# Attention scores in shared PSUM rings: row scores in two double banks, column scores in three single ones

### What does this kernel compute?

```python
def block(x, gamma, beta, wq, bq, wk, bk, wv, bv, wo, bo):     # x: (8, 128, 1024)
    h = group_norm(x, 32 groups) * gamma + beta
    q, k, v = wq @ h + bq, wk @ h + bk, wv @ h + bv
    w = softmax(q.T @ k / sqrt(channels of a head))           # per head, 1024 x 1024
    return x + wo @ (w @ v) + bo
```

### What does the change do?

Row scores take two slots of two banks each, so that a pair is one handover and one reduction over 128x1024. Column scores keep three banks. The bank `misc` is gone: small products that ScalarE reads (K0, K1, Q0, Q1, the transposed maxima) take a turn in the ring of the column scores, those that VectorE reads (averages, values, output) a turn in the ring of the row scores, values and output in one piece of 1024 columns. TensorE's order in a group becomes column pair, products with the values, column pair, both row pairs, small products. GpSimd takes over the normalisation of `h` and the leading parts of q and k. `places` numbers the turns of both rings.

```diff
-        s_ps = [psum(f"s_ps{i}", [P, HALF]) for i in range(BANKS)]
-        st_ps = [psum(f"st_ps{i}", [P, HALF]) for i in range(BANKS)]
+        s_ps = [psum(f"s_ps{i}", [P, 2, HALF]) for i in range(ROW_SLOTS)]
+        st_ps = [psum(f"st_ps{i}", [P, HALF]) for i in range(COLUMN_BANKS)]
         pv_ps = psum("pv", [P, HALF])
-        misc = psum("misc", [P, HALF])
...
+    def places(last):
+        columns, rows = {}, {}
+        for s in range(4):
+            for k in range(GROUPS):
+                for j in range(QUAD):
+                    columns[s, k, j] = len(columns)
+                if (k in FOR_ACT if s % 2 == 0 else k in (MAX1, MAX0)) and not (last and s == 3 and k == MAX0):
+                    columns[s, k, "other"] = len(columns)
+                for c in range(2):
+                    if not (last and s == 3 and k + LEAD >= GROUPS):
+                        rows[s, k, c] = len(rows)
+                if s % 2 == 0 and k in (AVG, V, O):
+                    rows[s, k, "other"] = len(rows)
+        return columns, rows
...
             def coefficients(u):
-                pool.sem_inc(scale_ready, 1)
+                nc.gpsimd.tensor_scalar(h[:, :], x_in[:, :], co[:, 2:3], co[:, 3:4], ALU.mult, ALU.add).then_inc(h_ready, 1)
             def split(n, which):
                 pool.wait_ge(evacuated, n)
-                split_parts(nc.gpsimd, own, which)
+                own.done(nc.gpsimd.tensor_copy(parts[which][:, 0, :], full[which][:, :]))
+                own.done(nc.gpsimd.tensor_tensor(parts[which][:, 1, :], full[which][:, :], parts[which][:, 0, :].bitcast(F32),
+                                                 ALU.subtract))
...
             def maximum(n, slot, pair, c):
-                for r in range(2):
-                    dve.wait_ge(scores_ready, n + r + offset + 1)
-                    reduce = nc.vector.tensor_reduce(half_nmax[:, c, column:column + 1], s_ps[bank(n + r)][:, :],
-                                                     AX.X, ALU.max, negate=True)
+                dve.wait_ge(rows_ready, n)
+                reduce = nc.vector.tensor_reduce(half_nmax[:, c, th, :, pair % MP], s_ps[slot][:, :, :],
+                                                 AX.X, ALU.max, negate=True)
...
-                        for r in range(2):
-                            n = STEP * s + 4 * k + 2 * c + r
-                            pe.wait_ge(max_done, last_in_bank(n) + 1 + 4)
-                            row_scores(n, ms // 2 % 2, ms % 2, pair, c, r)
+                        n = rows[s, k, c]
+                        pe.wait_ge(rows_done, n + 1)
+                        row_scores(n % ROW_SLOTS, ms // 2 % 2, ms % 2, pair, c)
...
                         column_scores(k, 0)
-                        scores_ahead(k, 0)
-                        column_scores(k, 1)
                         if not (first and s == 0 and k == 0):
                             products(k - 1)
+                        column_scores(k, 1)
+                        scores_ahead(k, 0)
                         scores_ahead(k, 1)
-                        in_shared_bank(k)
+                        if (s, k, "other") in columns:
+                            for_act(k)
+                        if (s, k, "other") in rows:
+                            for_dve(k)
```

More of the change, by code:

```diff
@@ L109, in many_heads, with freed @@
     LEAD = 12
-    AVG, K0, K1, MAX1, Q0, Q1, V0, V1, MAX0, O0, O1 = 0, 3, 4, 5, 6, 7, 8, 11, 13, 14, 15
+    AVG, K0, K1, MAX1, Q0, Q1, V, MAX0, O = 0, 3, 4, 5, 6, 7, 8, 13, 14
+    FOR_ACT = (K0, K1, MAX1, Q0, Q1, MAX0)
     STATS = 8
     PAIRS = 2 * B // 2
-    BANKS = 3
-    STEP = 2 * UNITS
+    COLUMN_BANKS = 3
+    ROW_SLOTS = 2
     CONSTS = 6
[L119 to L125, removed]
+    def places(last):
[12 more added lines that the diff above has]
+        return columns, rows
+    COLUMNS, ROWS_USED = (len(order) for order in places(False))
+    def freed(n):
+        same = [m for m in range(-COLUMN_BANKS, n) if (m if m >= 0 else m + COLUMNS) % COLUMN_BANKS == n % COLUMN_BANKS]
+        return same[-1] + 1 + COLUMN_BANKS
     ctx = ExitStack()
@@ L151, in many_heads @@
         y = sb("y", [P, T])
-        half_nmax = sb("half_nmax", [P, 2, UNITS])
+        half_nmax = sb("half_nmax", [P, 2, 2, 2, MP])
         nmax = sb("nmax", [P, UNITS])
         nrest = sb("nrest", [P, MH])
+        idle = sb("idle", [P, 2])
         nparts = [sb(f"nparts{i}", [P, 2, MAX_PARTS, MP], BF16) for i in range(2)]
@@ L370, in _ @@
             pool.sem_inc(coef_ready, -1)
+            split(1, "k")
+            split(2, "q")
+            pool.sem_inc(evacuated, -2)
             split_max(1, 0)
@@ L390, in body @@
                 if not last:
+                    pool.sem_inc(parts_free, -2)
                     pool.sem_inc(evacuated, -4)
@@ L427, in coefficients, with values @@
                 nc.vector.tensor_scalar(co[:, 1:2], co[:, 0:1], -1.0, eps, ALU.mult, ALU.add).then_inc(coef_ready, 1)
-            def values(n, par, c, of_next=False):
-                dve.wait_ge(misc_for_dve, n)
+            def values(n, slot, par, of_next=False):
+                dve.wait_ge(rows_ready, n)
                 if of_next:
[L432 to L442, removed]
+                    return nc.vector.tensor_tensor(
+                        full["v"][:, :].rearrange("p (s c) -> p s c", s=TILES),
+                        s_ps[slot][:, :, :].rearrange("p a (s c) -> p (a s) c", c=P),
+                        kept["value_weights"][:, P:2 * P].rearrange("p (a c) -> p a c", a=1).to_broadcast([P, TILES, P]),
+                        ALU.add)
+                return nc.vector.tensor_tensor(
+                    vT[par][:, :, :, 0:CH],
+                    s_ps[slot][:, :, :].rearrange("p a (s h c) -> p (a s) h c", h=HEADS, c=CH),
+                    bvb[:, :].rearrange("p (a h c) -> p a h c", a=1, h=HEADS).to_broadcast([P, TILES, HEADS, CH]),
+                    ALU.add)
             def invert(n):
@@ L457, in maximum, with output @@
-            def maximum(n, pair, c, offset=0):
-                th = pair // MP
-                for r in range(2):
-                    column = th * MH + r * MP + pair % MP
-                    dve.wait_ge(scores_ready, n + r + offset + 1)
-                    reduce = nc.vector.tensor_reduce(half_nmax[:, c, column:column + 1], s_ps[bank(n + r)][:, :],
-                                                     AX.X, ALU.max, negate=True)
[L465 to L472, removed]
+            def output(n, slot, nothing=False):
+                dve.wait_ge(rows_ready, n)
+                if nothing:
+                    own.done(nc.vector.tensor_copy(idle[:, :], s_ps[slot][:, 0, 0:2]))
+                else:
+                    own.done(nc.vector.scalar_tensor_tensor(
+                        out=y[:, :], in0=s_ps[slot][:, :, :].rearrange("p a t -> p (a t)"), scalar=wo[:, P:P + 1],
+                        in1=x_res[:, :], op0=ALU.add, op1=ALU.add))
+                dve.sem_inc(rows_done, 1)
+                dve.sem_inc(y_ready, 2)
@@ new lines, in maximum @@
+            def maximum(n, slot, pair, c):
+                th = pair // MP
+                dve.wait_ge(rows_ready, n)
+                reduce = nc.vector.tensor_reduce(half_nmax[:, c, th, :, pair % MP], s_ps[slot][:, :, :],
+                                                 AX.X, ALU.max, negate=True)
+                if pair % MP != MP - 1 or c == 0:
+                    reduce.then_inc(rows_done, 1)
+                else:
+                    own.done(reduce)
+                    dve.sem_inc(rows_done, 1)
+                    nc.vector.tensor_tensor(nmax[:, th * MH:(th + 1) * MH].rearrange("p (r m) -> p r m", r=2),
+                                            half_nmax[:, 0, th, :, :], half_nmax[:, 1, th, :, :],
+                                            ALU.min).then_inc(nmax_ready, 1)
@@ L476, in _ @@
                 statistics(part)
[L477 to L487, removed]
+            coefficients(1, 0)
+            own.done(values(2, 1, 0))
+            dve.sem_inc(rows_done, 1)
             dve.sem_inc(y_ready, 1)
-            dve.sem_inc(misc_for_dve, -3)
             for pair in range(LEAD):
                 for c in range(2):
-                    maximum(4 * (pair - LEAD) + 2 * c, pair, c, 4 * LEAD)
-            dve.sem_inc(scores_ready, -4 * LEAD)
+                    maximum(2 * pair + c + 3, c, pair, c)
+            dve.sem_inc(rows_ready, -(2 + 2 * LEAD))
             dve.wait_ge(g_in, 2)
@@ L500, in body @@
             def body(first=False, last=False):
+                _, order = places(last)
                 for s in range(4):
                     u = s // 2
-                    no_output = first and u == 0
                     for k in range(GROUPS):
[L505 to L519, removed]
+                        if s % 2 == 0 and k == 5:
+                            if first and u == 0:
+                                dve.sem_inc(den_ready, 1)
```

(145 more changed lines are left out.)

200 lines of the change are left out of this document (50 added, 150 removed).

### What did one profiled run look like?

The page is one execution under the profiler, slowest core; times in us unless marked ns, Lnnn a source line. Parts: engine busy times, 40 slices in busy tenths (PEclk is TensorE's granted clock), DMA queues, the critical chain, the costliest instruction groups (busy, mean ns, idle before and its releaser), DMA issues. The chain is left out here.

```text
span 2512.8 us, 34220 instructions
## 1 busy us (share of the span) xinstructions
PE 2274.7 (91%) x11776; PEld 1093.3 (44%) x11776; DVE 1809.0 (72%) x3172; ACT 1721.5 (69%) x3107; POOL 401.3 (16%) x631
## 2 busy tenths in 40 slices
PE   2989898989999998989898989999897999999999
PEld 1333333333333333333333333333332788888887
DVE  1787878767784778687658767787871777777776
ACT  1377667657764676676547656766665888888887
POOL 3001010101101010101010101101001333333331
PEclk9999999989995899899869989999996999999999
DMA  7144251505333242516041505245110111111111
GB/s 142 14 58 62 40 88 28 87 25 79 53 50 57 46 61 42 72 34 95 18 60 41 87 16 87 41 61 70 37 35 27 53 62 61 52 45 55 61 48 45
DMA packets 63695, 137.64 MB, mean 55 GB/s; under 512 B 14880, under 2 KB 26272, under 8 KB 63392
## 3 DMA queue, kind: packets, MB, share of 16 engines
q1 hardware_dynamic: 60064, 133.90, 29.0%
q10 hardware_dynamic: 3456, 1.57, 0.4%
HBM read 57.31 MB, written 22.02 MB: 32 GB/s over the span
## 5 line engine op out<-in xcount | busy, mean ns | idle before, releaser
L463 DVE TENSOR_REDUCE h_half_nmax<-h_s_ps 128x1 f32<-128x512 f32 x2048 | 1287.8, 684 | 464.4 <-PE h_s_ps L705 451.5
L618 ACT ACTIVATE h_probs<-h_st_ps 128x512 f32<-128x512 f32 x2048 | 1086.4, 600 | 472.9 <-PE h_st_ps L842 468.5
L842 PE MATMUL h_st_ps<-h_qrep,h_krep 51*128 51x512 f32 x2048 | 699.7, 474 | 88.8 <-ACT h_probs L618 57.1
L705 PE MATMUL h_s_ps<-h_krep,h_qrep 48*128 48x512 f32 x2048 | 680.7, 495 | 106.9 <-DVE h_half_nmax L463 83.8
L705 PEld LDWEIGHTS h_s_ps<-h_krep,h_qrep 48*128 48x128 f32 x2048 | 281.4, 195 | 738.1 <-DVE h_half_nmax L463 633.1
L696 PE MATMUL h_pv<-h_probs,h_vT 128*32 128x512 f32 x4096 | 587.4, 648 | 0.0
L842 PEld LDWEIGHTS h_st_ps<-h_qrep,h_krep 51*128 51x128 f32 x2048 | 303.7, 195 | 321.7 <-ACT h_probs L618 202.6
L1364 PE MATMUL o_s<-o_k,o_q 128*128 128x512 f32 x768 | 224.5, 428 | 8.4 <-DVE o_q L1185 5.8
L1364 PE MATMUL o_pv<-o_pT,o_vT 128*128 128x512 f32 x768 | 208.1, 406 | 0.8 <-ACTq L1291 0.8
L1179 DVE TENSOR_TENSOR o_pT<-o_t,o_pT 128x512 fp32r<-128x512 f32 x256 | 164.5, 685 | 47.4 <-ACT o_pT L1316 44.9
L360 POOL TENSOR_SCALAR h_nparts<-h_nmax 128x16 bf16<-128x16 f32 x64 | 16.4, 256 | 1135.2 <-DVE h_nmax L471 1135.2
(11 more groups left out here) (108 smaller groups left out, 1255.5 us busy)
## 6 DMA issues: line engine op xcount, KB each, us to landing
h_krep<-h_kp SPq DMA_DIRECT2D x96, 256.0 KB, 9.3
h_qrep<-h_qp SPq DMA_DIRECT2D x192, 128.0 KB, 12.3
x_res<-out_dram SPq DMA_DIRECT2D x32, 512.0 KB, 3.4
num<-av SPq DMA_DIRECT2D x128, 64.0 KB
rrep<-rden_dram SPq DMA_DIRECT2D x16, 512.0 KB
out_dram<-o_y SPq DMA_DIRECT2D x16, 512.0 KB
h_x_in<-out_dram SPq DMA_DIRECT2D x15, 512.0 KB, 3.4
out_dram<-h_y SPq DMA_DIRECT2D x15, 512.0 KB, 2.7
```

The costliest lines, as they stand in the source:

```text
L463: reduce = nc.vector.tensor_reduce(half_nmax[:, c, column:column + 1], s_ps[bank(n + r)][:, :], AX.X, ALU.max, negate=True)
L618: nc.scalar.activation(probs[g % 2][:, j, :], st_ps[bank(n)][:, :], ACT.Exp, scale=1.0 / CH ** 0.5).then_inc(exp_done, 1)
L705: nc.tensor.matmul(s_ps[bank(n)][:, :], qrep[par][rows, th, m, tile * P:(tile + 1) * P], krep[par][rows, m, c * HALF:(c + 1) * HALF], star ...
L842: nc.tensor.matmul(st_ps[bank(n)][:, :], krep[par][rows, quad * 2 + m, st * P:(st + 1) * P], qrep[par][rows, th, quad * 2 + m, :], start=T ...
```

### How fast was the old version?

| | |
|---|---|
| median of 3 runs | 2512.8 us (2506.13 to 2544.38) |
| profiled execution, its own time | 2514.53 us |
| its span in the trace | 2512.8 us |
| mean granted TensorE clock | 0.948 |
| TensorE / VectorE / ScalarE / GpSimd busy | 91% / 72% / 69% / 16% |

### What happened to the run time?

The edit saved 3.6% of the run time.

The changed kernel took 2422.28 us (median of 4, 2413.91 to 2429.16) against 2515.79 us before (median of 4): ratio 0.9639, 95% interval 0.9588 to 0.969. It is faster by 93 us where 225 us were forecast. The mean granted clock was 0.933 (0.948 before), but the trace of before has no clock record for its first 109 us, whose matmuls ran at the low level too (products with the values of 1.93 us), so these two means can't be set against each other. In the eight-head stage alone it was 0.94 in both (windows 110:1900 before, 110:1812 after).

The account below looks back on a forecast made before the run. No engine was full; a ring of waits through an exponential bound each group. Saving 0.49 us in 512 groups gives 250 us, less 25 us for prologue and projections: 225 us, forecast 2290 us, range 2210 to 2400.

Parts of the forecast that it names:

- The loop after the change: Eight-head stage, plain group: products with the values 1.00, second column pair to reader 0.53, two exponentials 1.11, handover 0.10: 2.74 us.
- A group loses 0.49 us, 512 of them 250 us: Eight-head stage: a plain group falls from 3.23 to 2.74 us, which over 512 groups saves 250 us.
- What bounds the kernel before: Eight-head stage: a ring of waits; the fourth column product, on three banks, waits for an exponential, 0.42 us idle.
- Small products cost what they did: Eight-head stage: small products' cost unchanged; projection matmuls holding up the score rings share a 25 us deduction with the prologue.
- The start-up costs time: Prologue: longer splits on GpSimd cost time, within the 25 us deduction shared with projections in the rings.
- Density alone does not lower the clock: TensorE's clock: denser work alone seems not to lower it; the second stage held 1.00 at 554 of 562 us busy.
- the rival: Eight-head stage: low clock for a quarter of groups adds 365 us, ending near 2650 us; slower by over 2% given 0.05.

### Why was the prediction right in direction and wrong in size?

**The main cause of the measured gain is that in each of 512 groups TensorE no longer waits for a VectorE reduction ahead of its fourth row tile, and the products with the values no longer stand behind a fourth column tile that waits for a bank: a group away from small products took 2.94 us before and 2.67 us after, 138 us in all. The small products gave back 46 us of it**, and the kernel went from 2515.8 to 2422.3 us.

- *The loop after the change* (products with the values, reader of the second column pair, two exponentials, handover; forecast 2.74 us): right, 2.67 measured. With every exponential over half of its columns a plain group took 2.39 to 2.52 us; with every reduction over half of its scores it stayed at 2.67.
- *A group loses 0.49 us, 512 of them 250 us*: this is the step that failed first. It took 3.23 us for a plain group before, from a group that stood among projections: the wait for an exponential in it followed a 0.69 us evacuation on ScalarE. A group away from small products took 2.94 us. With 0.27 in place of 0.49 the term is 138 us, not 250.
- *What bounds the kernel before* (the fourth column product waits for an exponential): wrong for plain groups, though not by much. Their loop went through VectorE: row pair, reader 0.54, one reduction and handover 0.74, column pair 0.66, products with the values 1.00, together 2.94. The order and the banks are worth next to nothing apart: with the new order alone the plain group took 3.17 us, since three single banks hold the fourth row tile for a reduction; with the double banks alone 2.90 us, since three column banks hold the fourth column tile ahead of the products. That second wait is the one that the prediction named; it lay 0.04 us under the loop through VectorE. Only with both gone does the loop through two exponentials remain.
- *Small products cost what they did*, with 25 us allowed for starting up and for projections in the ring: wrong in sign for projections, which got cheaper by 1.4 us an image, and too small for the rest, 4.3 us dearer. Three causes are in the traces. A product for VectorE behind both row pairs waits 1.1 us for the slot of the pair just before it; moved between the pairs it did not wait, and its group was 1.15 us shorter. The copy of the sums, 0.59 us, was hidden before and now stands in the loop; moved into ScalarE's gap it took 3.28 us groups to 2.76 and the kernel to 2372.0 us. And ScalarE issues the two DMAs of the transposed maxima at once after their cast, 1.50 us, before the next exponentials; before, one exponential went first. This last is read from the traces and wasn't tried alone.
- *The start-up costs time*: it gained 5 us.
- *Density alone does not lower the clock; the rival has the denser stage at the low clock for a quarter of its groups*: no run speaks against the first. The low clock took 205 us of the stage after (110 to 1800 us) and 215 before (110 to 1890), an eighth of it in both and not a quarter, and the mean clock was 0.94 in both. The stretch at 0.66 that the prediction read this from had no denser work ahead of it but a pause: TensorE had stood still for 4.54 us, up to 1234.9 us, and the low clock ran from 1232.5 to 1304.1 us. What the prediction didn't see is how far the clock moves with the form of the loop: with the new order alone it was 0.84 in the stage, with the banks alone 0.82, and those kernels took 2800 and 2740 us. In the first the longer groups at the full clock explain 125 of the 287 us by which the stage grew.

The Trainium skill, in "Perfetto Trace Analysis", section "Optimization Strategy", says that the same gap repeating on the engine that should be saturated can mean too few PSUM buffers. The traces agree with a limit: TensorE's repeated 0.31 us wait before went with the double banks, but the group got shorter only once the order had changed as well (2.90 us with the banks alone).

### What carries over to other kernels?

Read the period of a loop from a stretch where nothing else happens, and count start to start: a group among small products has other waits than the 512 that carry the sum. When the main loop gets shorter, look at what had been hiding in its slack (a copy, a DMA issue, a product that takes the buffer just filled), as that is charged in full from then on. In a ring of two slots, a third user of a group waited less between the two than behind them (the group was 1.15 us shorter), though here a later wait for a DMA took most of that back. And a buffering change and an order change may be worth next to nothing one at a time.

### What did the runs show of the hardware?

The low clock (1.2 of 2.4 GHz) came after TensorE had stood still or waited, not after denser stretches. In the kernel before it came five times between 110 and 1890 us, and each time it began inside a pause of TensorE of 4.41 to 5.04 us. These pauses stand where the loop over pairs of images returns to its start (six turns, five returns), ahead of the first column pair, and the profile names nothing that ended them:

```profile
760.34 0.79 PE L842 MATMUL h_st_ps<-h_qrep,h_krep 51*128 51x512 f32 x2 [4.41 <-issue]
```

```profile
733.00:756.00 23.00, 20.75 (x123) 7.33 (x115) 19.76 (x37) 16.47 (x32) 0.94 (x4) 1.00 0.01 2
760.00:800.00 40.00, 39.66 (x121) 13.39 (x121) 18.84 (x33) 19.33 (x36) 4.46 (x9) 0.50 0.20 46
```

(The last two lines are windows in us: start and end, length, busy us and count of TensorE, its weight loads, VectorE, ScalarE and GpSimd, then the granted clock, DMA share and GB/s.)

The changed kernel has the same five pauses, of 4.44 to 4.83 us, and the clock fell in each. They cost both kernels about 24 us, so they have no part in the gain. Where the loop is entered and left, TensorE waited 0.8 to 1.2 us at the same place in both. What fills a pause is open. One of them in the changed kernel, with the stretches behind it:

```profile
953.90 0.80 PE L764 MATMUL h_st_ps<-h_qrep,h_krep 51*128 51x512 f32 x2 [4.83 <-issue]
```

```profile
953.00:973.00 20.00, 18.01 (x67) 6.98 (x68) 8.71 (x11) 9.16 (x17) 2.34 (x5) 0.50 0.18 43
977.00:1013.00 36.00, 33.04 (x188) 12.87 (x184) 25.94 (x24) 24.32 (x48) 10.09 (x9) 1.00 0.76 96
```

In the changed kernel the clock also fell, for 14 us or less at a time, behind waits of 0.8 to 1.2 us among its small products, where it had not fallen in the kernel before. A plain group costs 4.07 us at the low clock in the changed kernel and 4.59 before. With the new order alone, behind 15.18 of 18 us busy and no wait over 1.2 us, the low clock lasted over 100 us although TensorE was busy 46.43 of 50 us in it.

The Trainium skill, "TensorE: Matmul & The Clock Gate", section "What's actually happening", says that throttled is the default and that activity releases it. The falls agree with that. The low stretches do not agree with a quick release: in the kernel before, two of the five lasted 72 us, with TensorE busy 39.66 of 40 us in one of them, and the other three lasted 24 us. What decides how long the low clock lasts is open: with half of each exponential TensorE was busy only 1405 of 1597 us of the stage, and the clock was 0.96.
